# First mixture of experts: routing and dispatch batch by batch inside the attention ahead of it, rows scattered to expert places instead of gathered

**Profile.** The page is one execution under the profiler, slowest core; times in us unless marked ns, Lnnn a source line. Parts: engine busy times, 40 slices in busy tenths (PEclk is TensorE's granted clock), DMA queues, the critical chain, the costliest instruction groups (busy, mean ns, idle before and its releaser), DMA issues. The chain is left out here.

```text
span 3058.4 us, 64776 instructions
## 1 busy us (share of the span) xinstructions
PE 2624.3 (86%) x19820; PEld 2204.4 (72%) x19821; DVE 1954.8 (64%) x6103; ACT 1544.6 (51%) x4636; POOL 914.8 (30%) x820
## 2 busy tenths in 40 slices
PE   6984985899986799999947599999999988799996
PEld 5662553666664699999926399999999977467774
DVE  5667323778874788788843567777777766435554
ACT  5875221899985555555543344444444433213332
POOL 2111785211102322222244411111111244436664
PEclk9995755899997899999978799999999988899998
DMA  6003555999201201111034433323332233756666
GB/s 192 2 2 134 88 93 123 330 369 344 91 2 45 76 33 49 41 45 35 21 115 129 152 105 101 104 86 99 102 102 84 91 108 107 291 131 117 117 117 157
DMA packets 241444, 346.39 MB, mean 113 GB/s; under 512 B 30592, under 2 KB 208312, under 8 KB 238112
## 3 DMA queue, kind: packets, MB, share of 16 engines
q1 hardware_dynamic: 202208, 282.08, 28.5%
q0 software_dynamic: 38976, 61.11, 10.6%
HBM read 108.56 MB, written 150.64 MB: 85 GB/s over the span
## 5 line engine op out<-in xcount | busy, mean ns | idle before, releaser
L666 PE MATMUL bank<-norm_t_high,w 128*128 128x256 f32 (+1 forms) x2176 | 449.0, 288 | 8.3 <-DVE w L865 8.3
L830 ACT ACTIVATE probs<-bank,neg_max 128x256 f32<-128x256 f32 (+1 forms) x512 | 224.4, 443 | 400.4 <-DVE inv L946 388.6
L666 PEld LDWEIGHTS bank<-norm_t_high,w 128*128 128x128 f32 x2176 | 365.1, 195 | 8.9 <-issue 8.9
L1269 ACT ACTIVATE probs<-neg_scores,bound 128x256 f32<-128x256 f32 (+1 forms) x768 | 366.8, 486 | 3.5 <-DVE bound L1340 3.1
L666 PE MATMUL bank<-norm_t_low,w 128*128 128x256 f32 (+1 forms) x1088 | 311.0, 286 | 0.0
L1340 DVE CUSTOM_DVE_ANT_0 neg_scores<-bank,table 128x256 f32<-128x256 f32 (+1 forms) x768 | 261.7, 397 | 62.4 <-PE bank L1181 62.4
L981 POOL TENSOR_TENSOR summed<-turned 128x512 f32<-128x512 f32 x64 | 82.4, 1288 | 632.8 <-DVE turned L897 623.0
L838 ACT ACTIVATE probs_t<-bank 128x384 fp32r<-128x384 f32 (+1 forms) x256 | 139.4, 545 | 231.5 <-PE bank L736 195.5
L952 DVE SCALAR_TENSOR_TENSOR x_sb<-bank,inv,x_sb 128x256 f32<-128x256 f32 (+1 forms) x512 | 224.3, 480 | 33.8 <-DVE inv L946 17.4
L726 PE MATMUL bank<-k,q 128*128 128x256 f32 (+1 forms) x1536 | 243.6, 295 | 0.0
L3017 POOL DMA_INDIRECT sums<-norm_ffn x127 | 197.3, 1553 | 152.2 <-ACT norm_ffn L2914 137.5
(11 more groups left out here) (439 smaller groups left out, 6051.4 us busy)
## 6 DMA issues: line engine op xcount, KB each, us to landing
rows<-blank SPq DMA_DIRECT2D x1, 77976.0 KB, 241.2
z<-norm_t_high SPq DMA_DIRECT2D x96, 256.0 KB, 2.5
z<-norm_t_low SPq DMA_DIRECT2D x96, 256.0 KB, 2.5
norm_ffn<-rows SPq DMA_DIRECT2D x127, 152.0 KB, 2.7
weights<-in_experts SPq DMA_DIRECT2D x1, 17024.0 KB
q_turned<-halves SPq DMA_DIRECT2D x256, 64.0 KB
k_turned<-halves SPq DMA_DIRECT2D x256, 64.0 KB
rows<-in_attention SPq DMA_DIRECT2D x7, 1280.0 KB
```

The lines of the kernel that those rows point to most:

```text
L666: ins = nc.tensor.matmul(out, stationary(a), moving(c), start=(kt == 0 and m == 0), stop=(kt == n - 1 and m == 2))
L830: ins = nc.scalar.activation(probs[j % 2][:, t, 0:width], s_bank[j % 2][:, score_columns(causal, t)], ACT.Exp, bias=neg_max[j % 2][:, t:t ...
L1269: ins = nc.scalar.activation(probs[q % 2][g][:, t, 0:width], neg_scores[g][:, t, 0:width], ACT.Exp, bias=bound[q % 2][:, g, t:t + 1], scal ...
```

**Starting point.**

- median of 3 runs: 3060.59 us (3055.8 to 3062.24)
- the profiled execution: 3060.16 us, span 3058.4 us, mean granted PE clock 0.914
- PE busy: 2624.3 us (86%)
- DVE busy: 1954.8 us (64%)
- ACT busy: 1544.6 us (51%)
- POOL busy: 914.8 us (30%)

**Task.**

```python
_d['L0_attn_x'] = jax.random.normal(..., (8, 256, 256), dtype=_x0.dtype)
...
su = x_flat @ w_shared_up
y_s, g_s = jnp.split(su, 2, axis=-1)
shared = jax.nn.silu(g_s) * y_s @ w_shared_down
scores = jax.nn.sigmoid(x_flat @ w_gate)
_, topk_idx = jax.lax.top_k(scores, TOPK)                # TOPK = 6, 64 experts
w = jnp.take_along_axis(scores, topk_idx, axis=-1)
w = w / w.sum(-1, keepdims=True) * ROUTE_SCALE
flat_e = topk_idx.reshape(-1)
oh = jax.nn.one_hot(flat_e, E, dtype=jnp.int32)
pos = jnp.take_along_axis(jnp.cumsum(oh, axis=0), flat_e[:, None], axis=1)[:, 0] - 1
valid = pos < CAP                                        # CAP = 128
x_disp = jnp.zeros((E, CAP, C), x.dtype).at[flat_e, pos].set(x_flat[token_ids], mode='drop')
up = jnp.einsum('ecd,edh->ech', x_disp, w_up)
g_r, v_r = jnp.split(up, 2, axis=-1)
h_r = jax.nn.silu(g_r) * v_r
out_r = jnp.einsum('ech,ehd->ecd', h_r, w_down)
y_ts = out_r[flat_e, pos_c]
y_ts = jnp.where(valid[:, None], y_ts, 0.0)
routed = (y_ts.reshape(N, TOPK, C) * w[:, :, None]).sum(axis=1)
return (shared + routed).reshape(B, T, C)
```

**Patch.** The routing becomes a class whose steps are called at fixed quads of the first attention. The batch of two tiles whose attention output was just added is measured (DVE, POOL), normalised (ACT), transposed (PE), routed by logits, top 6 and ranks (PE, DVE), and sent: 12 indirect DMAs of POOL a batch, three a quad, write its rows, each with its weights and its own token number, to the places of their experts in a table of device memory. Batches 0 to 5 are routed in the quads; all of batches 0 to 4 and 4 of the 12 scatters of batch 5 are sent there. The other 8 scatters, and batches 6 and 7 with their 24, stay in the mixture's stage (batch 6 is measured and normalised in the attention). The one-hot matmuls and the token table are gone. The table of places is written with blanks during the attention, 11 MB more. In the loop over experts a plain DMA of SP reads each expert's rows, and POOL only adds the products. The shared expert stays between the experts, with a second hidden buffer. The expert weights are loaded from the start of the stage.

```diff
+class Places:
+    FIRST, PER_BATCH, EARLY = 7, 4, 6
+    STATS, NORMED, TURNED, CHOSEN, RANKED, SENT = 0, 1, 2, 2, 3, 4
+    in_front = 4
...
+    def batch_at(self, q, step):
+        b, rest = divmod(q - step - self.FIRST, self.PER_BATCH)
+        last = self.EARLY if step <= self.NORMED else self.EARLY - 1
+        return b if rest == 0 and 0 <= b <= last else None
...
+    def send(self, pool, b, first, end):
+        if b == 0 and first == 0:
+            pool.wait_ge(self.scratch.blank_rows, 16)
+        pool.wait_ge(self.row_ready, b + 1)
+        for n in range(first, end):
+            t, k = b * QT + n // self.cfg.top, n % self.cfg.top
+            self.nc.gpsimd.indirect_dma_start(self.scratch.rows, bass.IndirectOffsetOnAxis(self.slot[:, t, k:k + 1], 0),
+                                              self.rows[:, t, :], None).then_inc(self.sent, 16)
+
+    def pool_end(self, pool, q):
+        b = self.batch_at(q, self.STATS)
+        if b is not None:
+            self.rstd(pool, b)
+        for part in range(self.PER_BATCH):
+            b = self.batch_at(q, self.SENT + part)
+            if b is not None:
+                each = self.in_front if b == self.EARLY - 1 else QT * self.cfg.top // self.PER_BATCH
+                self.send(pool, b, part * each, (part + 1) * each)
...
+    def choose(self, dve, b):
+        nc, E, top = self.nc, self.cfg.E, self.cfg.top
+        dve.wait_ge(self.logits_read, b + 1)
+        for t in range(QT):
+            ins = nc.vector.max(self.best[:, t, :], self.padded[:, t, 0:E])
+        self.after(dve, ins)
+        self.after(dve, nc.vector.tensor_copy(self.best[:, :, top:8], self.padded[:, :, E:E + 8 - top]))
+        for t in range(QT):
+            ins = nc.vector.match_replace(self.left[:, t, :], self.best[:, t, :], self.padded[:, t, :], -BIG)
+        self.after(dve, ins)
+        need(dve, self.ranks_done, b)
+        nc.vector.tensor_tensor(self.chosen_bf[:], self.left[:, :, 0:E], self.padded[:, :, 0:E], ALU.not_equal)
+        self.after(dve, nc.vector.tensor_tensor(self.chosen[:], self.left[:, :, 0:E], self.padded[:, :, 0:E], ALU.not_equal))
+        for t in self.tiles(b):
+            ins = nc.vector.tensor_tensor(self.seen[:, t + 1, :], self.seen[:, t, :], self.chosen[:, t % QT, :], ALU.add)
+            if t == b * QT:
+                self.after(dve, ins)
+        ins.then_inc(self.chosen_ready, 1)
...
 def narrow_attention_stage(..., dispatch=None):
@@ PE
+                    if dispatch:
+                        dispatch.tensor_turn(pe, q - 1, [s_bank[g][:, P:2 * P] for g in range(4)])
...
+                        if dispatch and g == 3:
+                            dispatch.tensor_strip(pe, q, t_bank[1][:, NB:NB + P])
@@ ACT
+                    if dispatch:
+                        dispatch.scalar_begin(act, q)
...
+                    if dispatch:
+                        dispatch.scalar_middle(act, q)
@@ DVE
+                        if dispatch:
+                            dispatch.vector_turned(dve, q - 1, g, s_bank[g][:, P:2 * P])
...
+                    if dispatch:
+                        if dispatch.batch_at(q, dispatch.STATS) is not None:
+                            dve.wait_ge(y_added, dispatch.batch_at(q, dispatch.STATS) + 1)
+                        dispatch.vector_end(dve, q)
@@ POOL
-                for b in range(B):
-                    keys(b)
+                dispatch.pool_setup(pool)
+                keys(0)
+                for q in range(QUADS):
+                    b, n = place_of(q)
+                    if n == 0 and b + 1 < B:
+                        keys(b + 1)
+                    dispatch.pool_end(pool, q)
...
 def fixed_experts_stage
@@ SP
-                sp.dma_start(scratch.table.rearrange("(p t) r -> p t r", p=P), rows[:]).then_inc(table_stored, 16)
+                sp.dma_start(up_w[:], up_in).then_inc(weights_loaded, 16)
+                sp.dma_start(down_w[:], down_in).then_inc(weights_loaded, 16)
+                sp.wait_ge(places.sent, 16 * TILES * TOP)
+                for e in range(E):
+                    if e >= RING:
+                        sp.wait_ge(added[(e - RING) % SUMS], landed(e - RING))
+                    sp.dma_start(tile_rows[e % RING][:], scratch.rows[e * ROOM:e * ROOM + P, :]).then_inc(row_loaded[e % RING], 16)
@@ DVE, first = batch 6, second = batch 7
+                places.statistics(dve, second)
...
+                places.read_logits(dve, first, logits_of(first))
+                places.choose(dve, first)
+                places.read_ranks(dve, first, ranks_of(first))
+                places.finish(dve, first)
+                places.read_logits(dve, second, logits_of(second))
+                places.choose(dve, second)
+                places.read_ranks(dve, second, ranks_of(second))
+                places.finish(dve, second)
@@ POOL
-                for n in range(E + AHEAD):
-                    if n < E:
-                        need(pool, product_ready, n - RING + 1)
-                        nc.gpsimd.indirect_dma_start(tile_rows[n % RING], None, scratch.table, bass.IndirectOffsetOnAxis(gather_ids[:, n:n + 1], 0))\
-                            .then_inc(row_loaded[n % RING], 16)
-                    e = n - AHEAD
-                    if e >= 0:
-                        pool.wait_ge(product_ready, e + 1)
-                        need(pool, added[e % SUMS], landed(e) - 16)
-                        nc.gpsimd.indirect_dma_start(scratch.sums[e % SUMS], bass.IndirectOffsetOnAxis(add_ids[:, e:e + 1], 0), product[e % OUT_RING][:], None,
-                                                     compute_op=ALU.add).then_inc(added[e % SUMS], 16)
+                places.rstd(pool, B - 1)
+                for b in range(places.EARLY - 1, B):
+                    places.send(pool, b, SENT_BEFORE if b == places.EARLY - 1 else 0, QT * TOP)
+                for e in range(E):
+                    pool.wait_ge(product_ready, e + 1)
+                    need(pool, added[e % SUMS], landed(e) - 16)
+                    ids = tile_rows[e % RING][:, cfg.id_at:cfg.id_at + 1].bitcast(I32)
+                    nc.gpsimd.indirect_dma_start(scratch.sums[e % SUMS], bass.IndirectOffsetOnAxis(ids, 0), product[e % OUT_RING][:], None,
+                                                 compute_op=ALU.add).then_inc(added[e % SUMS], 16)
```

More of the change, by code:

```diff
@@ L93, in __init__ @@
         self.blank_ids = self.blanks.enter_context(nc.sbuf_tensor("blank_ids", [P, BLANK_TILES], I32, side="right"))
+        self.blank_wide = self.blanks.enter_context(nc.sbuf_tensor("blank_wide", [P, BLANK_WIDE], F32, side="right"))
         self.split = ExitStack()
@@ L1407, in write_zeros, with __init__, sb, sem @@
                      core.blank[:, 0:C].rearrange("p (a c) -> p a c", a=1).to_broadcast([P, TILES + 1, C])).then_inc(scratch.zeroed, 16)
-def fixed_experts_stage(core, cfg, router_in, up_in, down_in, shared_in, tables_in, scratch):
+class Places:
+    FIRST, PER_BATCH, EARLY = 7, 4, 6
+    STATS, NORMED, TURNED, CHOSEN, RANKED, SENT = 0, 1, 2, 2, 3, 4
+    SETUP = 7
+    in_front = 4
+    def __init__(self, core, cfg, scratch, stack, router_in, earlier_in, base_in, token_in, shared_in):
+        nc, E = core.nc, cfg.E
+        self.nc, self.core, self.cfg, self.scratch = nc, core, cfg, scratch
+        def sb(name, shape, dtype=F32):
+            return stack.enter_context(nc.sbuf_tensor(core.unique(name), shape, dtype, side="right"))
+        self.norm_t = sb("norm_ffn", [P, KT, TILES * P])
+        self.rows = sb("rows", [P, TILES, cfg.row])
+        self.shared = sb("shared", [P, 2 * KT * cfg.shared + C])
+        self.router_w = sb("router_w", [P, KT, E])
+        self.base = sb("base", [P, 1, E])
+        self.token = sb("token", [P, TILES], I32)
+        self.earlier = sb("earlier", [P, P])
+        self.earlier_bf, self.ones_bf = sb("earlier_bf", [P, P], BF16), sb("ones_bf", [P, P], BF16)
+        self.seen = sb("seen", [P, TILES + 1, E], BF16)
+        self.chosen_bf = sb("chosen_bf", [P, QT, E], BF16)
+        self.padded, self.left = (sb(n, [P, QT, E + 8 - cfg.top]) for n in ("padded", "left"))
+        self.chosen, self.exps, self.places = (sb(n, [P, QT, E]) for n in ("chosen", "exps", "places"))
+        self.best, self.slot_best = sb("best", [P, QT, 8]), sb("slot_best", [P, QT, 8])
+        self.total, self.inv = sb("total", [P, QT]), sb("inv", [P, QT])
+        self.slot = sb("slot", [P, TILES, 8], I32)
+        self.var_eps, self.minus_half = sb("var_eps", [P, QT]), sb("minus_half", [P, QT])
+        def sem(name):
+            return nc.alloc_semaphore(core.unique(name))
+        self.loaded, self.setup, self.chain = sem("places_loaded"), sem("places_setup"), sem("places_chain")
+        self.stats_ready, self.meanvar_ready = sem("places_stats"), sem("places_meanvar")
+        self.pool_step, self.shift_ready = sem("places_pool_step"), sem("places_shift")
```

(192 more changed lines are left out.)

245 lines of the change are left out of this document (69 added, 176 removed).

**After the run.** Slower: a run takes 0.89% more time than it did.

With the change the kernel takes 3086.3 us (median of 10 runs, 3084.62 to 3088.86; two more took 3085.56 and 3093.4 us) against 3060.77 us before, measured on the same chip; the ratio is 1.0089, 95% interval 1.0077 to 1.0102. The forecast was 3026 us with a range of 2998 to 3054 us.

The account below looks back on a forecast made before the run. The prediction took POOL to bound the new stage, and PE or the addition's landing the loop. Stage -24, loop -28 and -3, attention +20 sum to -35 us: 3026 us, range 2998 to 3054.

Parts of the forecast that it names:

- what the attention would pay: First attention: six batches of added routing steps at an estimated 3.3 us each, 20 us more.
- the two savings: Stage before the first expert: 24 us less; expert loop: 28 us less, plus 3 us at most from its first 17 experts.
- The rival: Attention: DVE chains and scatters delay every quad 2 us, loop stays 3 us an expert; +60 - 24, about 3097 us; slower 0.08.
- From the attention's end to the first expert: Norm, routing and dispatch stretch: bounded by POOL with 32 scatters, 50 us instead of 74, 24 us less.
- In the loop 31 us were forecast: Expert loop without gathers: 47 experts x 0.6 = 28 us less, first 17 experts 3 us at most.
- the middle value between the slow and the fast clock: Expert loop: 2.45 us an expert, between 2.66 (PE at clock 0.50) and 2.24 (addition's landing at full clock).

**Why the prediction was wrong.**

**The cause.** The change made the kernel 25.5 us slower (3086.3 against 3060.8 us) because it put 64 indirect DMAs of POOL under an attention that they hold up. The attention took 71.9 us more: 26.1 us for the routing's own steps (it ended at 253.5 us with the scatters left out, at 227.4 us before) and 45.8 us for the scatters. Of those, 30.1 us came from the way they were issued, nine following each other without a pause: with the same scatters held to three a quad the attention ended at 269.2 us and the kernel was level with the one before (ratio 1.0007, interval 0.9992 to 1.0023).

**The step that failed: what the attention would pay, forecast as 20 us.** The prediction summed the work added to each engine and its order, 3.3 us a batch, and took the scatters as POOL's own business. That misses two things of unequal size.
- The scatters were priced at nothing for the others, because POOL had the room. It did, but PE, ACT and DVE stood still late in each run of nine, in gaps for which the profile names no cause (in one batch ACT 5.5 us on "issue", in another DVE 5.6 us on "remote"). 45.8 us of error. Neither the bytes nor POOL's occupancy does it: with rows of 64 bytes in place of 1344 the attention ended at 297.2 us against 299.3 us, and with plain instructions of nearly the same length in place of the scatters at 258.3 us. A part of the 45.8 us is PE's own work at a lower clock: from 182 to 212 us the granted clock was 0.88 with the scatters and 1.00 without them, and PE's busy time per instruction 0.102 us (21.66 us for 213) against 0.090 us (23.87 us for 264). How much of the whole this makes was not separated.
- The routing's own steps came to 26.1 us, 4.4 us a batch where 3.3 were estimated: 6 us of error. With the scatters out PE is 24, DVE 24 and ACT 22 of 30 us busy, where it was 26, 19 and 25 in the kernel before. No engine is full; that each waits for the others' new steps, as the estimate had it, is our reading and was not tested.

With the smaller misses of the two savings, 1.4 us in the stage and 6.2 us in the loop, these are 59.5 of the 60 us between 3026 and 3086 us.

**The rival.** The prediction did name the attention as the way to the other side, by chains and scatters that fill POOL. It priced it at +60 us with a loop that gained nothing, 3097 us, and slower had a chance of 0.08. The attention's price was close (72 us), but by luck: POOL's fullness costs about 5 of the 46 us of the scatters (plain instructions in their place), and the loop did gain. The range's upper end, 3054 us, lay 32 us below the result.

**"Three scatters a quad" was not what the program said.** POOL is held back at two points of a batch: it waits for DVE's statistics of the next batch (14.0 us at 186 us), sends three scatters behind them, and waits for the keys to copy. The parts of the next three quads follow with no wait of their own that isn't met already, so their nine scatters run as one piece behind the keys. Reading what POOL waits for at each quad, and not the quad number it is called with, would have shown it ahead.

**It stood in the trace of before.** The last layer's attention of the kernel before has the same scatters, six in a run, and the group that gave the scatter's price of 0.97 us was taken from there. Its timeline:

```profile
2418.16 0.60 ACT L838 ACTIVATE probs_t<-bank 128x512 fp32r<-128x512 f32 x1 [1.50 <-PE bank L736]
...
2446.94 0.96 POOL L2519 DMA_INDIRECT rows<-rows,slot  x1 [0.30 <-issue]
2448.20 0.96 POOL L2519 DMA_INDIRECT rows<-rows,slot  x1 [0.30 <-issue]
...
2450.82 0.60 ACT L838 ACTIVATE probs_t<-bank 128x512 fp32r<-128x512 f32 x1 [4.25 <-DMA sums<-product,add_ids]
2451.94 0.69 DVE L888 TENSOR_TENSOR k<-bank,k 128x512 fp32r<-128x512 f32 x1 [4.50 <-ACT k L812]
```

ACT's idle time before this copy is 1.5 us where no scatter runs and 4.25 us at the end of a run of six. That was no single case. The kernel has 256 such copies between 1041 and 2613 us. Nine of them have more than 2.5 us of idle time before them (2.8 to 4.4 us): all nine in the last layer, one within 2 us of the end of each of the nine runs of six. The releaser named there, an addition of the first layer done 1900 us earlier, is a sign that the profile doesn't know what the engine waited for. The price of a scatter was read from its own duration and not from its neighbours' idle time.

**What held.** From the attention's end to the first expert the prediction had 50 us for 74 us; 51.2 us for 73.8 us were measured. POOL's 32 scatters took 40.3 us of it, 1.27 us each, the last ending at 346.6 us. In the loop 31 us were forecast and 24.8 us came: without the gathers PE is the bound, at the low clock. In the window from 430 to 462 us PE is busy all 32 us by the profile (the ends of matmuls are modelled there) at a granted clock of 0.50 (the 1.2 GHz level), and the additions follow each other every 2.72 us (440.20, 442.93, 445.65), above the 2.45 us assumed and near the 2.66 us of PE's work that the window of before had shown. PE being busy throughout did not lift the clock in that stretch, so the middle value between the slow and the fast clock should have been the slow one.

**The data and the issuing.** The scatters with a twentieth of the bytes gave back only 2.1 us. The Trainium skill's page "SBUF — State Buffer", in its section "Who interferes with whom", says: "DMA never contends with a compute engine." A DMA that seems stalled by DVE is by that page one issued by GpSimd that got its descriptors late. As for the data moved the runs agree with it, by those 2.1 us. As for indirect DMAs issued by POOL the measurement decides otherwise: the scatters kept their 0.96 us, and PE, ACT and DVE were the ones that waited, so that the attention ended 45.8 us later.

**What stays open.** What POOL's issuing of indirect DMAs shares with the other engines' progress was not found. PE went on at one matmul at a time inside a group without waits, and which of the queues, semaphores or memory ports stands behind that no run here tells. The loading of instructions doesn't look like it: from 180 to 215 us the instruction queues moved four packets with the scatters and four without, in 0.4% of the DMA engines' time or less. Nor is it separated whether a run's length or its place in the batch costs; for the length speak the nine runs of six in the last layer. It wasn't tried either how long a run may be: threes with pauses cost 0.25 us a scatter, six already cost the last layer's ACT 2.8 us more idle time (4.25 against 1.5 us), and the three and nine of a batch together 8.7 us (a batch took 35.9 us with them and 27.2 us without).

**What to carry to other kernels.**

An indirect DMA of POOL under other engines' work is priced by what they lose while it is issued, not by POOL's spare time: here 0.72 us each in runs of nine, 0.25 us in threes with pauses of 1 to 2.5 us. Before work is hidden under a stage, look in the trace for a place where the same instruction already runs beside such work, and compare the neighbours' idle times with and without it. And check that a schedule "by quads" is one: an engine that is called in a quad but waits for nothing of it runs ahead and bunches its work.

**What the runs showed of the hardware.**

Nine indirect DMAs of POOL in a row, each 0.96 us with 0.30 us between, held up PE, ACT and DVE: with a run of three before them they lengthened a batch from 27.2 to 35.9 us; 10.6 us of plain POOL instructions in a row, at the same points, lengthened the whole attention by 4.8 us. Rows of 64 bytes cost the neighbours nearly what rows of 1344 bytes did (attention's end 297.2 and 299.3 us). The gaps carry the labels "issue" and "remote", and in single cases the name of a DMA long done. In the runs' stretches PE's granted clock fell: 0.77 to 0.89 in windows of 30 us between 122 and 272 us, against 1.00 up to 242 us with the scatters left out. PE stayed at the granted clock of 0.50 through a stretch in which it was busy 32 of 32 us.
